# A gated recurrence with expert distances: distances as a quadratic form of the ranks, stage unrolled

**Profile.** The page is one execution under the profiler, slowest core; times in us unless marked ns, Lnnn a source line. Parts: engine busy times, 40 slices in busy tenths (PEclk is TensorE's granted clock), DMA queues, the critical chain, the costliest instruction groups (busy, mean ns, idle before and its releaser), DMA issues. The chain is left out here.

```text
span 2897.0 us, 38836 instructions
## 1 busy us (share of the span) xinstructions
PE 2387.0 (82%) x12390; PEld 1630.1 (56%) x12390; DVE 1525.0 (53%) x3636; ACT 1120.9 (39%) x2945; POOL 981.1 (34%) x944
## 2 busy tenths in 40 slices
PE   5888887877789649999648887599999998997997
PEld 3445453444457526666425554256565777784876
DVE  3454456566552558888678871665651222233325
ACT  2222224565532115656434433354543333332330
POOL 3342423222225645555335555112110000008244
PEclk9999998888899869999869998799999999988999
DMA  6100000000027820000100000110000100003454
GB/s 222 75 0 0 0 1 0 1 0 0 0 115 248 259 68 1 0 0 0 48 15 15 15 8 2 29 30 15 23 33 0 66 0 0 0 0 113 153 168 149
DMA packets 85593, 135.66 MB, mean 47 GB/s; under 512 B 9186, under 2 KB 71011, under 8 KB 84323
## 3 DMA queue, kind: packets, MB, share of 16 engines
q1 hardware_dynamic: 73186, 100.63, 10.6%
q0 software_dynamic: 12288, 33.57, 3.7%
HBM read 77.41 MB, written 56.75 MB: 46 GB/s over the span
## 5 line engine op out<-in xcount | busy, mean ns | idle before, releaser
L2678 PEld LDWEIGHTS ps<-sb 128*128 128x128 f32 x1536 | 186.4, 191 | 54.6 <-DVE sb L2736 43.4
L348 POOL TENSOR_TENSOR sb<-sb 128x512 f32<-128x512 f32 x128 | 129.4, 1043 | 257.3 <-ACT sb L602 188.3
L2678 PE MATMUL ps<-sb 128*128 128x64 f32 x1536 | 191.8, 275 | 25.9 <-DVE sb L2736 24.1
L2650 POOL COPY sb<-sb 128x512 f32 x16 | 9.8, 611 | 362.6 <-DVE sb L2736 362.6
L1619 POOL TENSOR_TENSOR sb<-sb 128x512 f32<-128x512 f32 x128 | 129.5, 1046 | 6.5 <-ACT sb L1742 6.5
L769 PE MATMUL ps<-sb 128*128 (+1 forms) x192 | 98.7, 676 | 39.1 <-DVE sb L911 26.7
L1989 PE MATMUL ps<-sb 128*128 128x512 f32 x256 | 123.0, 637 | 3.5 <-DVE sb L2161 3.5
L911 DVE TENSOR_TENSOR sb<-ps,sb 128x512 f32<-128x512 f32 x128 | 85.4, 688 | 76.6 <-PE ps L797 52.2
L797 PE MATMUL ps<-sb 64*128 64x256 f32 x512 | 108.8, 461 | 19.0 <-DVE sb L911 18.8
L2662 PE MATMUL ps<-sb 128*128 (+1 forms) x408 | 121.5, 404 | 2.4 <-PEq L2633 2.4
L849 ACT ACTIVATE sb<-sb 128x256 f32<-128x256 f32 x256 | 103.3, 404 | 46.3 <-DVE sb L911 45.4
(11 more groups left out here) (422 smaller groups left out, 5872.0 us busy)
## 6 DMA issues: line engine op xcount, KB each, us to landing
sb<-xs SPq DMA_DIRECT2D x80, 256.0 KB, 3.8
ys<-sb SPq DMA_DIRECT2D x80, 256.0 KB, 2.6
xs<-sb SPq DMA_DIRECT2D x20, 512.0 KB, 15.0
sb<-gates SPq DMA_DIRECT2D x32, 256.0 KB, 4.7
sb<-w_exp SPq DMA_DIRECT2D x1, 4616.0 KB, 15.2
sb<-x SPq DMA_DIRECT2D x8, 512.0 KB, 3.9
xr<-sb SPq DMA_DIRECT2D x32, 128.0 KB, 2.9
sb<-xr SPq DMA_DIRECT2D x8, 512.0 KB, 4.4
```

What stands on the lines that cost most here:

```text
L348: ins = pool.tensor_tensor(self.kb[:, m, b, :, :], bc(keys(m, b), 1, HH), bc(const(self.core, "head"), 2, NS), ALU.mult)
L2678: ins = pe.matmul(gate(i, n)[:, m, :], W[n][:, KD + k, m * P:(m + 1) * P], x[:, k, :], start=False, stop=(k == KD - 1), skip_group_check=True)
```

**Starting point.**

| | before |
|---|---|
| median of 3 executions | 2902.41 us (2897.18 to 2905.53) |
| profiled execution | 2898.82 us |
| its span | 2897.0 us |
| PE busy in the span | 2387.0 us (82%) |
| DVE, ACT, POOL busy | 1525.0, 1120.9, 981.1 us |
| granted TensorE clock, mean | 0.921 |

**Computes.**

```python
forget_gate = sigmoid(einsum('bsd,hd->bsh', input_seq, W_f) + b_f)
input_gate = sigmoid(einsum('bsd,hd->bsh', input_seq, W_i) + b_i)
gate_sum = forget_gate + input_gate + EPS
forget_norm, input_norm = forget_gate / gate_sum, input_gate / gate_sum
new_info = input_norm * (einsum('bsd,hd->bsh', input_seq, W_h) + b_h)
log_cumprod = cumsum(log(forget_norm + EPS), axis=1)
padded = concatenate([zeros, log_cumprod], axis=1)
scaling = exp(log_cumprod[:, -1:, :] - padded[:, :-1, :])
hidden = cumsum(scaling * new_info, axis=1) + exp(log_cumprod) * initial_hidden[:, None, :]
...
xe = einsum('ti,eir->ter', x, Vg)                 # x is hidden, Vg is (8, 256, 64)
proj = einsum('ter,eir->tei', xe, Vg)
residuals = norm(x[:, None, :] - proj, axis=-1)   # one per token and expert
rw = softmax(-residuals, axis=1)
```

**Modification.** The squared distance of a token to an expert's plane is written as the sum of squares of the hidden state, plus a quadratic form of the 64 ranks: with G = VgT Vg, it is |h|^2 + xeT (G - 2I) xe. G - 2I is made once, for two experts at a time, as a 128 x 128 matrix with two blocks (8 matmuls and two DVE operations). For each group PE multiplies it with the ranks (4 matmuls of 512 columns, into banks 0 to 3), DVE multiplies the result with the ranks (4 operations of 512 columns), and PE sums the products over the partitions (2 matmuls with ones for |h|^2, 4 with a selector, all into 8 partitions of bank 6). ACT copies these 8 x 512 values, PE turns them by four small transposes, and DVE keeps them, limited to zero and above. The transposes of the hidden states, the products back to 256 features, the subtractions and the squares of the differences are gone, and with them the transposed expert matrices; the hidden states are written where they stay, without POOL's copy. The loop is unrolled. The gates of a group are computed two groups ahead, forget and input gates in turns, between the products with the matrix and the sums over the partitions. POOL's and ACT's steps are in another order, given by the code.

Below are the lines after the change, with what was removed left out; DVE's norm and the constants in the other stages stay as they were. `pair` is a new constant of 14 columns, zero but for the two columns that mark the upper and the lower 64 partitions.

```diff
+SIGNALS["gated"] = dict(gram=1, masked=1, metric=1, gates=3 * KD, sig=2 * KD, gsum=KD, recip=KD, shares=KD, ishares=KD, logs=KD, sums=KD, gaps=KD, exps=2 * KD, fresh=KD, decayed=KD, first=KD, norm=KD, hidden=KD, xe=E // 2, xeT=E // 2, hsq=1, z=E // 2, wz=E // 2, dist=1, dcopy=1, dturn=1, near=1)
 def stage_gated(core):
     nc = core.nc
     with Stage(core, "gated") as g:
+        R = E // 2
         w = lambda i: core.at(W_GATED + 512 * i, KD, D)
         Wf, Wi, Wh = w(0), w(1), w(2)
         Vg = core.at(W_GATED + 1536, KD, E * RANK)
...
+        bias = lambda i: core.at(W_GATED + 2560 + KD * i, KD)
         bf, bi, bh = bias(0), bias(1), bias(2)
         X, H = core.at(R1, KD, T), core.at(R2, KD, T)
         h0 = core.at(COND, KD, NB)
...
+        val, seg, eye, ones = const(core, "vals"), const(core, "seg"), const(core, "eye"), const(core, "ones")
+        pair = lambda r: const(core, "pair")[:, E - 2 - 2 * r:2 * E - 2 - 2 * r]
         blk = lambda i: core.at(R3 + 512 * i, GT)
         f, i_, gs, lc, gap, ex, ni = ([blk(2 * n + m) for m in range(KD)] for n in range(7))
...
+        wT = core.at(WA + K1, R, GT)
+        xeT, hsq = core.at(W_ADA, R, GT), core.at(W_ADA + 2 * K1, KD, GT)
+        metric, masked = core.at(W_ADA + 3 * K1, R, P), core.at(WA, R, P)
+        de = core.at(W_ADA + 3 * K1 + 512, GT)
+        norms = core.at(NORMS, 32 * E)
+        hg = lambda t: H[:, :, t * GT:(t + 1) * GT]
+        xbank = (7, 6, 7, 6)
+        ORDER = ((0, 0), (1, 0), (0, 1), (1, 1), (2, 0), (2, 1))
+        some = lambda t: t if t < GROUPS else None
         def split(a):
             return a.rearrange("p (b s) -> p b s", b=GB)
...
         with nc.Block() as block:
             @block.sync
...
             @block.gpsimd
             def _(pool):
...
+                def shares(t):
                     for m in range(KD):
                         pool.wait_ge(*g["recip"].done(t, m + 1))
                         g["shares"].mark(pool.tensor_tensor(f[m], f[m], gs[m], ALU.mult), t)
                         g["ishares"].mark(pool.tensor_tensor(i_[m], i_[m], gs[m], ALU.mult), t)
+                def decays(t):
                     for m in range(KD):
...
                         pool.wait_ge(*g["exps"].done(t, 2 * m + 1))
                         pool.wait_ge(*g["fresh"].done(t, m + 1))
                         g["decayed"].mark(pool.tensor_tensor(ni[m], ni[m], ex[m], ALU.mult), t)
                         pool.wait_ge(*g["exps"].done(t, 2 * m + 2))
...
+                        g["first"].mark(pool.tensor_tensor(split(lc[m]), split(lc[m]), bc(h0[:, m, t * GB:(t + 1) * GB], 2, NS), ALU.mult), t)
+                shares(0)
+                decays(0)
+                shares(1)
+                for t in range(GROUPS):
+                    if t + 1 < GROUPS:
+                        decays(t + 1)
+                    if t + 2 < GROUPS:
+                        shares(t + 2)
             @block.tensor
             def _(pe):
                 pe.wait_ge(core.loaded["gated"], 16)
...
+                def gates(t):
+                    if t >= 2:
+                        pe.wait_ge(*g["wz"].done(t - 2, R))
+                    elif t:
+                        pe.wait_ge(*g["sig"].done(0, 2 * KD))
+                    for n, m in ORDER:
+                        if t and n == 2:
+                            pe.wait_ge(*g["fresh"].done(t - 1, m + 1))
+                        for k in range(KD):
+                            ins = pe.matmul(core.bank(2 * n + m), (Wf, Wi, Wh)[n][:, k, m * P:(m + 1) * P], X[:, k, t * GT:(t + 1) * GT],
+                                            start=(k == 0), stop=(k == KD - 1))
+                        ins.then_inc(g["gates"].sem, 1)
+                def turned(t):
+                    pe.wait_ge(*g["dcopy"].done(t, 1))
+                    for j in range(TILES):
+                        ins = pe.transpose(core.bank(6)[:, E * j:E * (j + 1)], de[0:E, j * P:(j + 1) * P], eye[0:E, 0:E])
+                    ins.then_inc(g["dturn"].sem, 1)
+                def ranks(t):
                     pe.wait_ge(*g["hidden"].done(t, KD))
...
+                    for r in range(R):
                         if r >= 2:
                             pe.wait_ge(*g["xeT"].done(t, r - 1))
+                        elif r == 0 and t:
+                            pe.wait_ge(*g["xeT"].done(t - 1, R))
+                        elif t:
+                            turned(t - 1)
+                            pe.wait_ge(*g["near"].done(t - 1, 1))
                         for k in range(KD):
...
+                            ins = pe.matmul(core.bank(xbank[r]), Vg[:, k, r * P:(r + 1) * P], hg(t)[:, k, :], start=(k == 0), stop=(k == KD - 1))
                         ins.then_inc(g["xe"].sem, 1)
...
+                    pe.wait_ge(*g["metric"].done(0, 1))
+                    if t + 1 < GROUPS:
+                        pe.wait_ge(*g["sig"].done(t + 1, 2 * KD))
+                    for r in range(R):
+                        pe.wait_ge(*g["xeT"].done(t, r + 1))
+                        pe.matmul(core.bank(r), metric[:, r, :], xeT[:, r, :], start=True, stop=True).then_inc(g["z"].sem, 1)
+                def distances(t):
+                    pe.wait_ge(*g["xeT"].done(t, R))
+                    pe.wait_ge(*g["hsq"].done(t, 1))
+                    out = core.bank(6)[0:E, :]
+                    for k in range(KD):
+                        pe.matmul(out, ones[:, 0:E], hsq[:, k, :], start=(k == 0), stop=False)
+                    for r in range(R):
+                        pe.wait_ge(*g["wz"].done(t, r + 1))
+                        ins = pe.matmul(out, pair(r), wT[:, r, :], start=False, stop=(r == R - 1))
+                    ins.then_inc(g["dist"].sem, 1)
+                for r in range(R):
+                    for k in range(KD):
+                        v = Vg[:, k, r * P:(r + 1) * P]
+                        ins = pe.matmul(core.bank(7)[:, r * P:(r + 1) * P], v, v, start=(k == 0), stop=(k == KD - 1))
+                ins.then_inc(g["gram"].sem, 1)
+                gates(0)
+                gates(1)
+                pe.wait_ge(*g["masked"].done(0, 1))
+                for t in range(GROUPS):
+                    ranks(t)
+                    if t + 2 < GROUPS:
+                        gates(t + 2)
+                    distances(t)
+                turned(GROUPS - 1)
             @block.scalar
             def _(act):
                 act.wait_ge(core.loaded["gated"], 16)
...
+                def sigmoids(t):
+                    for i, (n, m) in enumerate(ORDER[:2 * KD]):
+                        act.wait_ge(*g["gates"].done(t, i + 1))
+                        if t:
+                            act.wait_ge(*g["fresh"].done(t - 1, m + 1))
+                        g["sig"].mark(act.activation((f, i_)[n][m], core.bank(2 * n + m), ACT.Sigmoid, bias=(bf, bi)[n][:, m:m + 1]), t)
                     act.preload_act_table_set("natural_log_exp_and_others")
...
+                def logs(t, m):
+                    act.wait_ge(*g["shares"].done(t, m + 1))
+                    g["logs"].mark(act.activation(f[m], f[m], ACT.Ln, bias=val[:, 1:2]), t)
                 def exps(t, m):
                     act.wait_ge(*g["gaps"].done(t, m + 1))
                     g["exps"].mark(act.activation(ex[m], gap[m], ACT.Exp), t)
                     g["exps"].mark(act.activation(lc[m], lc[m], ACT.Exp), t)
...
+                def ranked(t, r):
+                    act.wait_ge(*g["xe"].done(t, r + 1))
+                    if t:
+                        act.wait_ge(*g["wz"].done(t - 1, r + 1))
+                    g["xeT"].mark(act.activation(xeT[:, r, :], core.bank(xbank[r]), ACT.Copy), t)
+                sigmoids(0)
+                for m in range(KD):
+                    logs(0, m)
+                for m in range(KD):
+                    exps(0, m)
+                sigmoids(1)
+                for t in range(GROUPS):
+                    n, a = some(t + 1), some(t + 2)
+                    ranked(t, 0)
+                    ranked(t, 1)
+                    if n is not None:
+                        logs(n, 0)
+                    ranked(t, 2)
+                    ranked(t, 3)
+                    if t:
+                        act.wait_ge(*g["dist"].done(t - 1, 1))
+                    g["hsq"].mark(act.activation(hsq, hg(t), ACT.Square), t)
+                    if n is not None:
+                        logs(n, 1)
+                        exps(n, 0)
+                        exps(n, 1)
+                    if a is not None:
+                        sigmoids(a)
+                    act.wait_ge(*g["dist"].done(t, 1))
+                    if t:
+                        act.wait_ge(*g["dturn"].done(t - 1, 1))
+                    g["dcopy"].mark(act.activation(de[0:E, :], core.bank(6)[0:E, :], ACT.Copy), t)
             @block.vector
             def _(dve):
...
                 def sums(t, m):
                     dve.wait_ge(*g["logs"].done(t, m + 1))
...
```

(136 more changed lines are left out.)

**Estimate beforehand.** PE was taken to bound a group at 29.5 us; 108 us less between first and last states, 4 or up to 9 from the tail, 2 to 3 lost in front: some 112 less, 2790 us. Range: groups of 28.5 to 33 us.

**After the run.** Change in run time: -4.4%.

The kernel takes 2773.45 us (median of 4 executions, 2771.30 to 2774.66) against 2899.80 us for the kernel before, timed beside it on the same chip: the ratio is 0.9564, 95% interval 0.9552 to 0.9576, some 126 us less. The profiled span falls from 2897.0 to 2769.5 us. Of these 127.5 us, 125 lie in the gated stage, which went from 363 us (442.6 to 805.5) to 238 us (442.1 to 680.0); it begins 0.5 us earlier and what follows it is 2.0 us shorter.

A forecast was written before the change was run, and what follows sets the result against it.

The forecast's parts named there:

- PE's work of a group: Gated stage, per group: 30 matmuls of 512 columns at 0.88 us each, some 26 us, so PE bounds a group.
- The full clock in the stage: Gated stage: PE stays busy enough for the full clock, as in a later stretch 96% busy at 1.00.
- The prediction's strongest rival: Gated stage: PE held at the lower clock, 53 us a group, about 2970 us; chance of slower overall 0.02.
- Waits of PE in a group: Gated stage: 3 to 4 us for turns PE must wait for, making a group 29.5 us.
- The seven groups between first and last states: Gated stage: six groups at 29.5 us and one without gates at about 20, 197 instead of 305.5 us, 108 less.
- The tail: Gated stage after the last states: 26 us at partly low clock against 30, gaining 4, or up to 9.
- Making the matrix: In front of the gated stage's groups: making the matrix costs 2 to 3 us.
- DVE, forecast at 19 us a group: Gated stage, per group: DVE loses 16 subtractions, 11 of its 27.3 us, and gains four multiplications: some 19 us.
- Nothing given back in later stages: Stages behind the gated stage: their work is the same, so none of the saving is lost there.

**Why the prediction was right, and which term of its sum was off.**

The main cause of the 126 us: a group of 512 tokens now takes 28.0 us instead of 44.3, since its distances no longer need a second phase in which the three engines wait for each other. Before, PE made gates and ranks for 20.4 us, and then the products back to 256 features, DVE's subtractions and ACT's squares went round tile by tile for 23.9 us, in turn with the first phase: PE takes its work in a fixed order, and the next gates waited for the last subtraction, which reads banks that they use. After, the distances are 10 matmuls on PE (4 with the matrix, 6 sums), 4 multiplications on DVE, and small steps (a square, a copy, four small transposes) that hardly hold PE up; PE is busy for 26.9 of 28 us. By PE's order of time, 13.6 of the 16.3 us that a group lost come from this second phase (23.9 to 10.3 us). The other 2.7 come from gates and ranks, which have the same products as before (20.4 to 17.7 us): 2.1 of them are the gates' matmuls, which ran at a granted clock of 0.83 behind a wait of 4.63 us (12.69 us) and now run at 1.00 with no wait above 0.8 us ahead of them (10.57 us).

Three runs carry this. With the loop of the kernel before unrolled and nothing else, the kernel gained only 4 us, 1.7 of them in the stage. With the gates put back behind the distances, as before had them, the gain stayed and grew (2767.8 us, a group of 26.94 us), so gates that run ahead of the sums are no part of the cause and cost 1 us a group. With one PE product of 0.86 us a group left out, the group shrank by 0.85 us, so PE sets its length now. That the second phase of before was bound by the round and not by PE alone shows when half of ACT's squares were shortened in it from 256 to 8 columns: the stage became 16 us shorter with PE's work unchanged. That the shared banks helped to keep the two phases apart is read from the wait of the gates for the last subtraction; no run gave the phases separate banks, and an estimate from that wait is that they would be worth 4.6 us a group at most. Nor did a run put the quadratic form into the old order of DVE, ACT and GpSimd, or leave out only the copy of the hidden states: how much of the gain needed the new orders stays open.

Point by point:

- PE's work of a group, forecast as 30 matmuls of 512 columns at 0.88 us, some 26 us: the trace gives 10.57 + 3.60 + 3.60 + 1.88 + 1.98 + 5.42 + 0.41, 27.5 us with their overlaps and 26.9 busy. That is 0.9 us more than forecast (30 times 0.88 is 26.4, and the small transposes had no term of their own); the step was right and its size slightly low. The Trainium skill's page FP8 and Floating Point Precision, section TensorE Precision Notes, says that true float32 takes four passes through the array; the traces agree so far as they show it, with 0.86 us for 512 columns at the full clock of 2.4 GHz, four clocks a column.
- The full clock in the stage: forecast from a stretch 96% busy, and it is 1.00 in each middle group. The prediction's strongest rival, PE at the lower clock level and 2970 us, did not come: between the middle groups' instructions PE never stands still for more than 0.8 us. The clock was lower only where PE had waited: 0.94 from 470 to 499 us, behind a wait of 3.74 us for the first states, and after the wait of 4.41 us before the last group.
- Waits of PE in a group, forecast as 3 to 4 us: this is the term that was mis-sized most. The trace shows 1.06 us (0.28 + 0.78), some 2.4 us less, of which the longer work of PE hid 0.9: a group takes 28.0 us and not 29.5. DVE's keeping of the distances follows the transposes within 0.3 us, since DVE stands waiting for them, and the first rank product of the next group covers ACT's copy. The seven groups between first and last states took 190.4 us (first rank products from 469.6 to 660.0) instead of the forecast 197, 6.7 us less: six groups with gates took 169.3 instead of 177, and the one without gates 21.1 instead of 20.
- The tail, forecast as 26 us: 20 us (660.0 to 680.0), 6 us less. The forecast counted on a partly low clock; the half clock (0.50 from 660 to 664 us) lasted for two products and the small transposes, and then it was 0.98.
- Making the matrix, forecast as 2 to 3 us in front: the 8 products take 2.02 us, but the first states came 27.4 us after the stage's start, against 27.1 before. Most of it was given back: the first sum of two gates starts 4.6 us behind the first gate product (443.95 to 448.51) instead of 6.2 (442.63 to 448.78), as forget and input gates are taken in turns. That is read from the traces; no run undid it. The cost is 2 us less than forecast.
- DVE, forecast at 19 us a group: 22.2. The forecast took scans and additions at their durations of before; where GpSimd now works at the same time they are longer (below). In the middle groups DVE had room for it, so it cost nothing there.
- Nothing given back in later stages: right, they are 2 us shorter, which is within what executions of the kernel before differ by (2893.8 to 2908.0 us).

The three terms together (6.7 + 6 + 2) are the 15 us between the saving that these terms forecast (108 + 4 - 2, some 110 us; the text rounded up to 112) and the 125 us of the stage. All three were on the same side, so the time came out at 2773.45 us, 16.6 below the forecast 2790. The prediction laid its range for groups of 28.5 to 33 us, because the orders of DVE and ACT might add waits; the measured 28.0 lies below that, and the range had no room for the forecast waits not being there.

**What to carry to other kernels.**

Where two phases of a group take turns, ask what the second phase computes rather than how fast its engines are: here a product that went out to 256 features only to be squared and summed was replaced by one in the space of the ranks, and a round over three engines with it. When PE has become the full engine, each wait on it counts in full, so put a product that needs nothing of the others behind the last multiplication that another engine must finish; with the sums put ahead of the gates the two products with ones did it, worth 1 us a group, which the change as made gave away. In a forecast, price a wait between engines only where the last thing that it waits for is really late; the distance on the waiting engine's own queue may cover it.

**What the runs showed of the hardware beside it.**

DVE operations with two inputs in SBUF and GpSimd operations lengthen each other when they meet. In the kernel after, in order of time:

```profile
537.79 1.27 POOL L745 TENSOR_TENSOR sb<-sb 128x512 f32<-128x512 f32 x1 [7.25 <-ACT sb L846]
...
538.48 0.69 DVE L917 TENSOR_TENSOR sb<-ps,sb 128x512 f32<-128x512 f32 x1 [0.17 <-PE ps L800]
539.02 1.04 POOL L748 TENSOR_TENSOR sb<-sb 128x512 f32<-128x512 f32 x1
539.09 2.05 DVE L896 TENSOR_TENSOR_SCAN sb<-sb 128x512 f32<-128x512 f32 x1
...
542.51 1.22 DVE L909 TENSOR_TENSOR_SCAN sb<-sb 128x512 f32<-128x512 f32 x1
542.75 2.04 POOL L745 TENSOR_TENSOR sb<-sb 128x512 f32<-128x512 f32 x1 [2.68 <-DVE sb L905]
543.76 1.57 DVE L911 TENSOR_TENSOR sb<-sb 128x512 f32<-128x512 f32 x1
```

The scan that begins 0.07 us after a GpSimd multiplication takes 2.05 us instead of 1.2, and ends 1.08 us after GpSimd is done (540.06 us), where an undisturbed scan takes 1.22; the GpSimd multiplication that begins 0.24 us after a scan takes 2.04 instead of 1.27. DVE's multiplications with one input in PSUM (L917) keep their 0.69 us, also the one at 538.48 that runs while GpSimd works. The Trainium skill's page SBUF — State Buffer, section Who interferes with whom, says that an instruction of DVE with two inputs in SBUF contends with a GpSimd instruction that reads SBUF, that the ports which the two share are an exclusive lock, and that the order of issue decides which one blocks; the trace agrees, with the numbers just given. Over the stage the mean of the last scan went from 1279 to 1648 ns and that of the addition behind it from 747 to 1133 ns. Two groups of DVE in the kernel before, and then four in the kernel after, where L909 is the last scan and L911 the addition:

```profile
L883 DVE TENSOR_TENSOR_SCAN sb<-sb 128x512 f32<-128x512 f32 x16 | 20.5, 1279 | 0.0
...
L891 DVE TENSOR_TENSOR sb<-sb 128x512 f32<-128x512 f32 x16 | 11.9, 747 | 1.5 <-DVE sb L883 1.2
```

```profile
L909 DVE TENSOR_TENSOR_SCAN sb<-sb 128x512 f32<-128x512 f32 x16 | 26.4, 1648 | 0.0
L896 DVE TENSOR_TENSOR_SCAN sb<-sb 128x512 f32<-128x512 f32 x16 | 25.1, 1568 | 19.9 <-ACT sb L842 19.9
L917 DVE TENSOR_TENSOR sb<-ps,sb 128x512 f32<-128x512 f32 x32 | 21.8, 689 | 12.1 <-PE ps L800 12.1
L911 DVE TENSOR_TENSOR sb<-sb 128x512 f32<-128x512 f32 x16 | 18.1, 1133 | 0.5
```
